# An LSTM recurrence: x split at steps 14, 15 and 1, shares begun at step 1, the cell state kept in PSUM

### Which function is being tuned?

```python
xW = jnp.einsum('ntd,dg->ntg', x, Wx) + b
def step(carry, xw_t):
    prev_h, prev_c = carry
    a = xw_t + prev_h @ Wh
    i, f, o = sigmoid of the first three quarters of a
    g = jnp.tanh(a[:, 3 * Hdim:])
    next_c = f * prev_c + i * g
    next_h = o * jnp.tanh(next_c)
    return ((next_h, next_c), next_h)
...
logits = hs @ router_w + router_b            # then one of 8 experts for each position
expert_out = jnp.einsum('th,ehd->ted', hs, expert_w) + expert_b
x = x + out
```

### Which lines change?

The cell state moves from an SBUF tile to columns 384 to 448 of the forget gate's PSUM bank, which no gate uses; the share of the forget gate is put in last of the three and waits until the tanh of the cell has been read. POOL splits the x of the block after next at steps 14 and 15 (high half, first low quarter) and, for the next block, at step 1. Shares run at steps 1 to 12 instead of 3 to 14, with their terms in another order, each with a wait of its own. The experts' bias rows and the ones they are multiplied with become 128 rows high, all but two rows of the former zero.

```diff
-                then(pool.memset(later.cells[:, 1, :], 0.0))
...
-        self.ones2 = s.sb("ones2", [2, P], F16)
+        self.ones2 = s.sb("ones2", [P, P], F16)
...
-        self.cells = s.sb("cells", [P, 2, PAIR])
...
-        rows = s.sb("rows", [2, EK], F16)
+        rows = s.sb("rows", [P, EK], F16)
...
+        cells = f_ps[:, 384:384 + 2 * PAIR].rearrange("p (n x) -> p n x", n=2)
...
         def share_step(n):
-            return 3 + n // 4
+            return 1 + n // 4
...
-            sp.dma_start(rows[:, :], ahead.rows16).then_inc(experts_in, 16)
+            sp.wait_ge(rows_clear, 1)
+            sp.dma_start(rows[0:2, :], ahead.rows16).then_inc(experts_in, 16)
...
                     if c == 0:
-                        pe.wait_ge(xs_done, KD * sub + KD)
-                w, x, k = [(w, x, k) for w, x in ((wxh, xs_h), (wxh, xs_l), (wxl, xs_h)) for k in range(KD)][n]
+                        pe.wait_ge(xs_hi_done, sub + 1)
+                if c == 0 and n >= 4:
+                    pe.wait_ge(xs_done, KD * sub + n - 3)
+                w, x, k = [(w, x, k) for w, x in ((wxh, xs_h), (wxl, xs_h), (wxh, xs_l)) for k in range(KD)][n]
...
-                pe.wait_ge(f_done, T + 1)
-                put_share(par, i, f_ps, 0, 2)
                 pe.wait_ge(update_ready, 3 * T + 3)
                 put_share_halves(par, i, i_ps, 4, 6)
                 put_share(par, i, g_ps, 2, 4)
+                if T == 0:
+                    pe.wait_ge(cell_clear, 1)
+                else:
+                    pe.wait_ge(tanh_done, T)
+                put_share(par, i, f_ps, 0, 2)
...
+            def split_high(sub):
+                pool.tensor_copy(xs_h[:, :, :, :], x_of(sub)).then_inc(xs_hi_done, 1)
+            def split_low(sub, k):
+                when(xs_hi_done, sub + 1)
+                pool.tensor_tensor(xs_l[:, k, :, :], x_of(sub)[:, k, :, :], xs_h[:, k, :, :], ALU.subtract
+                                   ).then_inc(xs_done, 1)
...
+                if i == SB - 2 and sub < SUBS - 2:
+                    split_high(sub + 2)
+                if i == SB - 1 and sub < SUBS - 2:
+                    split_low(sub + 2, 0)
                 if sharing and i == 1:
-                    pool.tensor_copy(xs_h[:, :, :, :], x_of(sub + 1)).then_inc(xs_hi_done, 1)
-                if sharing and i in (2, 3):
-                    k = i - 2
-                    when(xs_hi_done, sub + 2)
-                    pool.tensor_tensor(xs_l[:, k, :, :], x_of(sub + 1)[:, k, :, :], xs_h[:, k, :, :], ALU.subtract
-                                       ).then_inc(xs_done, 1)
+                    split_low(sub + 1, 1)
...
+            pool.memset(rows[:, :], 0.0).then_inc(rows_clear, 1)
+            when(share_full, GC)
+            split_high(1)
+            split_low(1, 0)
...
+            dve.memset(cells[:, :, :], 0.0).then_inc(cell_clear, 1)
```

More of the change, by code:

```diff
@@ L1161, in recurrence @@
             ahead.gbias, ahead.rbias, ahead.count, ahead.ident, ahead.ident16, ahead.ones2)
-        hs, addends, factors, cells = ahead.hs, ahead.addends, ahead.factors, ahead.cells
+        hs, addends, factors = ahead.hs, ahead.addends, ahead.factors
         weh, wel = s.sb("weh", [P, KD, EK], F16), s.sb("wel", [P, KD, EK], F16)
-        rows = s.sb("rows", [2, EK], F16)
+        rows = s.sb("rows", [P, EK], F16)
         xs_h, xs_l = s.sb("xs_h", [P, KD, SB, B], F16), s.sb("xs_l", [P, KD, SB, B], F16)
@@ L1176, in recurrence @@
         share_ps, ffn_ps = (s.ps("share_ps"), rx_ps), [s.ps(f"ffn_ps{i}") for i in range(2)]
-        experts_in = s.sem("experts_in")
+        experts_in, rows_clear = s.sem("experts_in"), s.sem("rows_clear")
         hi_ready, h_ready, lo_ready = s.sem("hi_ready"), s.sem("h_ready"), s.sem("lo_ready")
@@ L1182, in recurrence @@
         f_done, o_done = s.sem("f_done"), s.sem("o_done")
-        update_ready, cell_done, tanh_done = (s.sem(n) for n in ("update_ready", "cell_done", "tanh_done"))
+        update_ready, cell_done, tanh_done, cell_clear = (
+            s.sem(n) for n in ("update_ready", "cell_done", "tanh_done", "cell_clear"))
         xs_hi_done, xs_done = s.sem("xs_hi_done"), s.sem("xs_done")
@@ L1574, in step @@
                                   ).then_inc(i_added, 1)
+                if T == 0:
+                    dve.wait_ge(cell_clear, 1)
                 dve.wait_ge(f_done, T + 2)
```

### What did one profiled run look like?

How to read it: one execution, slowest core, us unless ns; L and a number is a source line. 1 busy time by engine, 2 the same in 40 slices (tenths; PEclk the granted TensorE clock), 3 DMA queues, 4 the chain that set the end, 5 groups by cost and what they waited for, 6 DMA issues and landing times. The chain is left out here.

```text
span 2876.3 us, 95525 instructions
## 1 busy us (share of the span) xinstructions
PE 2682.5 (93%) x37206; PEld 2272.2 (79%) x37206; DVE 1858.2 (65%) x6088; ACT 1406.6 (49%) x4726; POOL 669.7 (23%) x1011
## 2 busy tenths in 40 slices
PE   3899999979999999999999988999999999999998
PEld 3788888858888888888888877777777777777776
DVE  7667666746666676666667655566566656666666
ACT  2455545535555555555555544444444444444443
POOL 2022224402222222222222212222222222222220
PEclk7999999989999999999999989899899989989999
DMA  3433434236554654555465520000000000000000
GB/s 126 139 132 126 137 130 159 92 124 202 171 170 161 200 177 161 194 177 165 156 202 184 170 101 6 7 7 7 7 7 7 7 7 7 7 7 7 6 7 10
DMA packets 130782, 278.54 MB, mean 97 GB/s; under 512 B 18118, under 2 KB 47046, under 8 KB 124328
## 3 DMA queue, kind: packets, MB, share of 16 engines
q1 hardware_dynamic: 123848, 252.66, 26.7%
q0 software_dynamic: 3584, 14.70, 1.4%
q10 hardware_dynamic: 3008, 6.39, 0.7%
HBM read 175.12 MB, written 98.57 MB: 95 GB/s over the span
## 5 line engine op out<-in xcount | busy, mean ns | idle before, releaser
L971 POOL TENSOR_TENSOR prob<-prob,rinv 128x512 f32<-128x512 f32 x256 | 260.0, 1041 | 830.7 <-DVE rinv L1017 828.9
L1423 ACT ACTIVATE forget<-f_ps 128x16 f32<-128x16 f32 x512 | 94.3, 184 | 503.6 <-PE f_ps L1252 503.5
L907 ACT ACTIVATE prob<-prob,nmax 128x512 f32<-128x512 f32 x256 | 184.4, 721 | 164.7 <-DVE nmax L1009 164.7
L1573 DVE TENSOR_REDUCE i_ps<-i_ps 128x16 f32<-128x32 f32 x512 | 102.3, 200 | 181.5 <-PE i_ps L1264 154.3
L1024 DVE COPY dist<-dist_ps 128x320 f32<-128x320 f32 x256 | 124.9, 488 | 121.2 <-PE dist_ps L727 121.2
L1333 PE MATMUL ffn_ps<-weh,hs 128*128 128x512 f16 x512 | 200.1, 437 | 0.0
L1468 POOL TENSOR_TENSOR now<-share,now 128x128 f16<-128x128 f32 x248 | 106.4, 429 | 384.3 <-DVE hs L1587 301.6
L1252 PE MATMUL f_ps<-hs,whh 128*128 128x32 f16 x4096 | 181.9, 178 | 0.0
L1252 PE MATMUL g_ps<-hs,whh 128*128 128x32 f16 x4096 | 181.6, 178 | 0.0
L1252 PE MATMUL o_ps<-hs,whh 128*128 128x32 f16 x4096 | 181.5, 178 | 0.0
L1564 DVE SCALAR_TENSOR_TENSOR acc<-ffn_ps,pick,acc 128x128 f32<-128x128 f32 x512 | 173.9, 342 | 2.4 <-PE ffn_ps L1333 2.1
(11 more groups left out here) (242 smaller groups left out, 8735.8 us busy)
## 6 DMA issues: line engine op xcount, KB each, us to landing
skew<-dist SPq DMA_DIRECT2D x256, 320.0 KB, 2.7
prob<-skew SPq DMA_DIRECT2D x256, 256.0 KB, 2.9
raw<-in_w_dram SPq DMA_DIRECT2D x48, 1024.0 KB, 5.4
part<-context SPq DMA_DIRECT2D x34, 1024.0 KB, 5.4
context<-split POOLq DMA_DIRECT2D x8, 1024.0 KB, 5.1
x_raw<-in_xT_dram SPq DMA_DIRECT2D x8, 512.0 KB, 6.2
x<-in_xT_dram ACTq DMA_DIRECT2D x4, 1024.0 KB, 9.5
raw_w<-in_wqkvo_dram SPq DMA_DIRECT2D x4, 1024.0 KB, 6.4
```

Of the source, the lines that this page charges most:

```text
L907: act.activation(prob[:, i, :], prob[:, i, :], ACT.Exp, scale=-1.0, bias=nmax[:, i:i + 1], accum_out=total[:, i:i + 1]).then_inc(exp_done, 1)
L971: pool.tensor_tensor(prob[:, i, :], prob[:, i, :], rinv[:, i:i + 1].to_broadcast([P, L]), ALU.mult).then_inc(prob_done, 1)
```

### How fast was the old version?

| | before |
|---|---|
| time, median of 3 | 2877.87 us (2876.97 to 2886.86) |
| the profiled execution | 2878.31 us, its span 2876.3 us |
| busy over the span | PE 93%, PEld 79%, DVE 65%, ACT 49%, POOL 23% |
| 2300 to 2400 us (recurrence), PE busy | 91.82 us, granted clock 0.90 |
| PEld before the expert load L1333, idle by "issue" | 35.3 us, 127 times, longest 0.4 |
| PEld before the share load L1271, idle by "issue" | 24.3 us, 89 times, longest 0.3 |

### What happened to the run time?

Faster: a run takes 5.5% less time than it did.

| | before | after |
|---|---|---|
| time, median | 2878.27 us | 2720.78 us (2720.21 to 2721.88) |
| ratio | | 0.9447, 95% interval 0.9429 to 0.9466 |
| the profiled execution's span | 2876.3 us | 2718.8 us |
| first write of the hidden state | 1705.99 us | 1703.38 us |
| last write of the hidden state | 2862.85 us | 2705.84 us |

The gain lies in the recurrence: 157.0 us earlier at the last write, 2.6 of them already there at the first.

The account below looks back on a forecast made before the run. The recurrence bounds the kernel: a PE, ACT and DVE loop of 1.97 us a step, plus PE's waits and a lower clock. Blocks save 124 us, the cell up to 5; 2760 us predicted, between 2725 and 2800.

Parts of the forecast that it names:

- The two waits: PE's waits for POOL at steps 0 and 3 of a block: both go, giving about 2.6 us a block.
- the other 2.2 us: Rest of a block's 4.8 us excess: steps at a lower clock and the gap behind the two-row matmul; most comes back.
- Step 1: Step of each block with the turn of x, two expert matmuls and four share terms: 0.3 to 0.5 us over.
- a block takes 32.3 us: A block of 16 recurrence steps falls from 36.3 to 32.3 us; 4.0 x 31 = 124 us saved.
- Steps that PE fills: Cell in PSUM: tanh 33 ns shorter, DVE operations perhaps 10 ns longer each; PE-filled steps gain nothing, up to 5 us in all.
- The share of the forget gate goes in last for free: In the recurrence, this share goes in after the tanh, while DVE multiplies, at no cost.
- The sum: Whole kernel: 124 us saved by the blocks and up to 5 us by the cell; 2760 us predicted.
- The prediction's rival: Cell's write and reads in PSUM cost the loop 0.3 us a step: 154 us lost, 2908 us; slower given 0.02.

### Why the prediction named the main mechanism and too small a gain

The main cause of the 157.5 us is the schedule: PE no longer stands still twice in each of 31 blocks, and its clock no longer falls afterwards. With the schedule alone the kernel took 2754.8 us against 2879.7 before, 124.9 us less.

Of this, 55.5 us are the clock: with both waits kept but filled with useless matmuls the kernel took 2824.2 us. The other 69.4 us, by subtraction, are the waits, less the work that moved into step 1. The remaining 34.0 us, from 2754.8 to 2720.8, come with the full-height bias rows and the cell in PSUM, with the order of the shares that it needs: with only the rows two high again the kernel took 2741.9 us, with only the cell back in SBUF 2739.0. In the traces a block of 16 steps went from 36.39 to 31.40 us.

Point by point:

- *The two waits, at steps 0 and 3 of each block, go and give about 2.6 us a block.* Right. The steps that held them took 1.12 us (at step 0) and 1.41 us (at step 3) more than an ordinary step with the clock held up, 2.5 together.
- *Most of the other 2.2 us are the lower clock and the gap behind the two-row matmul, and come back.* Right in kind, too cautious in size. All of it came back: 1.73 us a block from the clock (36.39 us, and 34.66 with the waits filled) and 0.54 from the rows (32.42 us with the schedule alone, 31.88 with the full-height rows and the new order of the shares added and the cell still in SBUF).
- *Step 1, which takes over share work, will be 0.3 to 0.5 us over.* It is 0.29 us over (2.23 against 1.94), at the low end.
- *So a block takes 32.3 us.* This step failed: the slow time left in a block was put too high. Sixteen ordinary steps of 1.97 us and the excess of step 1 make 31.8 us; another 0.5 us was left in for steps at a low clock, from no row. With the cell still in SBUF and all else changed a block took 31.88 us. That term cost the forecast some 15 us: 124 us saved would give 2754, and all but the cell's move gave 2739.0.
- *Steps that PE fills gain nothing from the cell in PSUM, so up to 5 us.* This failed too, and cost more. With the cell back in SBUF alone the kernel took 2739.0 us, 18.2 more, of which 15.4 lie between the first and the last write of the hidden state in the profiled runs. The tanh of the cell takes 34 ns less (217 to 183 ns), of the two DVE operations one takes 8 ns more and the other 7 less, and nearly every step became 30 ns shorter: 1.94 for 1.97 us. Even a step with two expert matmuls and four share terms had been set by the loop through the cell: before, PE began its products at 2308.76 us, 0.05 behind the end of the hidden state's write at 2308.71. A full PE isn't a late PE. The claim holds only for step 1 (2.23 us with the cell in either place) and for steps behind the two-row matmul (2.13 in either, and PE's product starts 0.23 us behind the write). So the rows and the cell help each other: undone one at a time they cost 21.1 and 18.2 us, 39.3 together, and both undone 34.0. Four steps of a block that gain 0.03 us only with full-height rows make 3.7 of these 5.3 us.
- *The share of the forget gate goes in last for free.* Ordinary steps bear this out: with the cell in SBUF and the new order they took the 1.97 us of before. Once a block the weight load of this share now waits 0.2 us for the tanh (33 times, 7.4 us), in a step that takes 1.94 us all the same. The order wasn't run alone.
- *The sum.* 124 us from 2877.9 makes 2754; the text said 2760, 6 us of caution without a row, and took nothing off for the cell. These 6 us, the 15 of the block and the 18.2 of the cell are the 39 us by which the forecast was too high. The traces also show the recurrence starting 2.6 us earlier than before (1703.4 against 1706.0 us); with the rows or the cell alone undone it starts at 1706.2 and 1706.4, so some 3 us of the difference to those kernels lie ahead of the recurrence, and the cause of that stays open. The prediction's rival, 0.3 us a step lost to a cell in PSUM, had the wrong sign: 0.03 us were won.

The Trainium skill, VectorE: DVE Perf Modes, section The TRN2 errata, gives ScalarE 52 cycles of 1.2 GHz less for a source in PSUM than in SBUF, 43 ns as an estimate from its table; the traces agree in direction, with 34 ns. The same table gives VectorE 62 cycles of 0.96 GHz more for a PSUM source, 65 ns as an estimate; here the product that has the cell as one of its two operands took 172 ns with it in PSUM against 179 to 181 in SBUF, so the measurement decides against it for this operation.

### What carries over to other kernels?

A stop of the matmul engine costs more than its own length when the clock falls behind it: price it with the slow steps that follow in the trace, and where it can't be removed, try work in it. When every cause of an excess is named and removed, predict the undisturbed step times as they are and keep doubts for the range. Whether a faster link in a loop pays is seen from how closely the next engine's first instruction follows the loop's last one, not from how busy that engine is.

### What was not expected of the hardware?

- One stop of 1.4 us in each block of 34.2 us, with the other taken away, was enough for the clock to fall to 1.2 GHz, after PE had already resumed, for 3.5 to 7 us. In the kernel before, 42 matmuls without use in the two stops of each block kept it at 2.4 GHz and saved 55.5 us.
- Before, blocks came in two lengths, ten of 35.5 to 35.7 us and twenty of 36.5 to 37.1. Step 4 to 5, right behind the second wait, took between 2.12 and 2.86 us: the same wait was not followed by a low clock in it each time. Why is open.
- A matmul on two rows is recorded as long as one on 128, 0.38 us, but the next one started 0.31 us behind it instead of 0.21, and at the low clock the load behind it waited 0.44 us.
- DVE lost nothing by reading its 16-column operand from PSUM: 172 ns against 179.
